# Second attention: maxima from 32-row strips with four heads side by side, and normalisations divided between ScalarE and GpSimd

### What is the reference?

```python
def _L0_attn_ref(x, Wq, Wk, Wv, Wo):              # 8 heads of 64, T = 1024 tokens, causal
    ...
    scores = jnp.einsum('bhqd,bhkd->bhqk', q, k) * scale
    scores = jnp.where(causal[None, None], scores, -jnp.inf)
    probs = jax.nn.softmax(scores, axis=-1)
    attn = jnp.einsum('bhqk,bhkd->bhqd', probs, v)
    return attn.transpose(0, 2, 1, 3).reshape(b, t, H * D) @ Wo.T

def _L0_ffn_ref(x, ...):                          # 4 groups of 256 tokens, 8 heads of 16
    for e in range(e_cnt):
        xn = _layernorm(x[:, e * n:(e + 1) * n, :], norm_w, norm_b)
        m = d // 2 ** e                           # group e reads 128, 64, 32, 16 features
        xm = xn[..., :m]                          # q, k, v of this group from xm
        ...
    attn = jax.nn.softmax(jnp.einsum('bhqd,bhkd->bhqk', q, k) * scale, axis=-1)
    attn_out = jnp.einsum('bhqk,bhkd->bhqd', attn, v)
    outs.append(attn_out[:, sl, :m] @ o_w[:m, :m].T + o_b[:m] + x[:, sl, :])   # padded to 128

x = x + _layernorm(_L0_attn_ref(_layernorm(x), Wq, Wk, Wv, Wo))
x = x + _layernorm(_L0_ffn_ref(_layernorm(x), ...))
```

### What was edited?

The `max2` product now reads only 32 of the 128 rows: the strip that holds a head's high key terms, at an offset of its own for each of the four heads of a group. The four heads follow each other directly in TensorE's order, each into a bank of its own, and the scheduler starts such a set when four banks are open, by its model. The high and low key terms of odd heads change places, and the rows for the maxima and their marks move accordingly. The normalisations compute mean and variance by an aggregate operation on VectorE, scale and shift on GpSimd, and apply them to two tiles on ScalarE and two on GpSimd; that of the projection reads PSUM and is applied on VectorE, without ScalarE's copy. The residual of the second layer goes from VectorE to ScalarE and GpSimd, and one of two clearings of the first attention's operands from GpSimd to VectorE. The scheduler's durations, its priorities (a long table, `PULL`, not shown) and three settings are new, so that the order of the first attention changes too. ScalarE runs one exponential on one element before its first other work.

```diff
+def strip_of(h, part):
+
+    return 2 * D2 * (h % 4 ^ part)
+
+
+def mark_row(pair, b):
+
+    return 2 * D2 * (b if pair else 2 + b)
...
-    return [("max2", a, b, h, qb) for h in range(4 * g, 4 * g + 4) for qb in range(HT)] + [("top2", a, b, g)]
+    return [("max2", a, b, h, qb) for qb in range(HT) for h in range(4 * g, 4 * g + 4)] + [("top2", a, b, g)]
...
+def side_of(item):
+
+    if item[0] == "max2" and item[3] % 4 == 0:
+        return 2
+    return int(item[0][:4] != "unit")
+
+
+def boost_of(item):
+
+    return 1000.0 if item[0] == "max2" and item[3] % 4 else 0.0
 
...
-                    side = p[0][0][:4] != "unit"
                     open_banks = sorted(bank_free)
-                    start = max(start, open_banks[RESERVED if side else 0])
+                    start = max(start, open_banks[(0, RESERVED, max(RESERVED, 3))[side_of(p[0])]])
                 turned = e == "P" and mode_of(p[0]) != mode
-                key = (start, STAY * turned - behind[p])
+                key = (start, STAY * turned - behind[p] - (boost_of(p[0]) if e == "P" else 0.0))
...
-SLACK, RESERVED, STAY = 1.59, 0, 341.5
+SLACK, RESERVED, STAY = 0.82, 1, 508.7
...
-        def tiles_of(n):
-            buffers = {"x": (x1, ya), "proj": (ya, ya), "y": (x1, xn), "xn": (x1, xn), "f": (xn, xn)}
+        def tiles_of(n, c):
+            buffers = {"x": (x1, ya), "y": (x1, None), "xn": (x1, xn), "f": (ya, ya), "resid": (x1, ya), "proj": (None, ya)}
             src, dst = buffers[n]
+            if n == "proj":
+                m = bank_of(("oproj", c))
+                return lambda t: m[:, (t - HT * c) * P:(t - HT * c + 1) * P], lambda t: dst[:, t, :]
             return lambda t: src[:, t, :], lambda t: dst[:, t, :]
...
-                        sp.dma_start(dst[2 * D2 * k:2 * D2 * k + 2 * D2, 4 * g + h, :], src[rows, part, :])\
+                        to = strip_of(h, k)
+                        sp.dma_start(dst[to:to + 2 * D2, 4 * g + h, :], src[rows, part, :])\
...
-                    row = TERMS + 32 * c
                     sp.wait_ge(cleared, after("cleared", item))
-                    sp.dma_start(ks[c][row:row + 1].bitcast(F32), ones[:, 0:32]).then_inc(ones_placed[c], 16)
+                    for h in range(0, H2, 2):
+                        row = mark_row(h // 2 % 2, c)
+                        sp.dma_start(ks[c][row:row + 1, h:h + 2].bitcast(F32), ones[0:32, 0:32]).then_inc(ones_placed[c], 16)
...
-                    row = TERMS + 32 * b
-                    sp.dma_start(qs[a][row:row + 1, 4 * g:4 * g + 4, :].bitcast(F32),
-                                 mrow2[:, TOPS2.index(item) % 2, :].bitcast(F32)).then_inc(maxrow2[a, b, g], 16)
+                    for pair in range(2):
+                        row, h = mark_row(pair, b), 4 * g + 2 * pair
+                        sp.dma_start(qs[a][row:row + 1, h:h + 2, :].bitcast(F32),
+                                     mrow2[2 * HT * pair:2 * HT * pair + 2 * HT, TOPS2.index(item) % 2, :].bitcast(F32))\
+                            .then_inc(maxrow2[a, b, g], 16)
...
+                    strip = slice(strip_of(h, 0), strip_of(h, 0) + 2 * D2)
                     if h % 4 == 0 and qb == 0:
                         pe.wait_ge(stacked2[a, "q", g], STACKED2)
                         pe.wait_ge(stacked2[b, "k", g], STACKED2)
-                        pe.wait_ge(ones_placed[b], 16)
-
-                    last = mm(m[:, :], qs[a][:, h, qb * P:(qb + 1) * P], ks[b][:, h, :], start=True, stop=True)
+
+                    last = mm(m[:, :], qs[a][strip, h, qb * P:(qb + 1) * P], ks[b][strip, h, :], start=True, stop=True)
...
-                if k == "norm":
-                    _, n, c = item
-                    src, dst = tiles_of(n)
-                    which = int(n != "y")
-                    act.wait_ge(pow_done, after("pow_done", ("stats", stats_for(n), c)))
+                if k in ("norm", "resid"):
+                    n, c = (item[1], item[2]) if k == "norm" else ("resid", item[1])
+                    src, dst = tiles_of(n, c)
+                    which = int(n != "resid")
+                    act.wait_ge(pow_done, after("pow_done", ("stats", "y" if k == "resid" else stats_for(n), c)))
                     if (n, c) == ("xn", 0):
 
                         act.wait_ge(ones1_placed[1], 16)
-                    for t in range(HT * c, HT * c + HT):
+                    for t in range(HT * c + (2 if k == "norm" else 0), HT * c + HT):
                         last = nc.scalar.activation(dst(t), src(t), ACT.Identity, scale=rstd[:, which, t:t + 1],
                                                     bias=shift[:, which, t:t + 1])
                     last.then_inc(evac_done, 1)
...
             def power(item):
                 _, n, c = item
                 pool.wait_ge(vec_done, after("vec_done", item))
-                which = slice(int(n != "y"), 2)
-                add(rstd[:, which, tiles(c)], var[:, which, tiles(c)], neghalf[:, which, tiles(c)], ALU.pow)\
+                which, ts = slice(int(n != "y"), 2), tiles(c)
+                forms = [(0, 1.0, EPS), (1, 1.0 + EPS, EPS * EPS)] if n == "y" else [(1, 1.0, EPS)]
+                for k, times, plus in forms:
+                    nc.gpsimd.tensor_scalar(var[:, k, ts], moments[:, ts, 1], times, plus, ALU.mult, ALU.add)\
+                        .then_inc(pow_done, 1)
+                nc.gpsimd.tensor_scalar(lowmean[:, ts], moments[:, ts, 0], -1.0, 0.0, ALU.mult, ALU.add)\
                     .then_inc(pow_done, 1)
+                pool.wait_ge(pow_done, after("pow_done", item) - 2)
+                add(rstd[:, which, ts], var[:, which, ts], neghalf[:, which, ts], ALU.pow).then_inc(pow_done, 1)
                 pool.wait_ge(pow_done, after("pow_done", item) - 1)
-                m = mean[:, int(n != "y"):int(n != "y") + 1, tiles(c)]
-                add(shift[:, which, tiles(c)], rstd[:, which, tiles(c)],
-                    m if n != "y" else m.to_broadcast([P, 2, HT]), ALU.mult).then_inc(pow_done, 1)
+                m = lowmean[:, ts].unsqueeze(1)
+                add(shift[:, which, ts], rstd[:, which, ts], m.to_broadcast([P, 2, HT]) if n == "y" else m, ALU.mult)\
+                    .then_inc(pow_done, 1)
+
+            def normp(item):
+                _, n, c = item
+                src, dst = tiles_of(n, c)
+                pool.wait_ge(pow_done, after("pow_done", ("stats", stats_for(n), c)))
+                if (n, c) == ("xn", 0):
+
+                    pool.wait_ge(ones1_placed[1], 16)
+                for t in range(HT * c, HT * c + 2):
+                    nc.gpsimd.tensor_scalar(dst(t), src(t), rstd[:, 1, t:t + 1], shift[:, 1, t:t + 1], ALU.mult, ALU.add)\
+                        .then_inc(tiles_done, 1)
+
+            def resid(item):
+                c = item[1]
+                pool.wait_ge(evac_done, after("evac_done", item))
+                for t in (HT * c, HT * c + 2):
+                    w = width(t)
+                    y = ya[:, t:t + 2, 0:w]
+                    add(y, y, ob_bc[:, 0:w].unsqueeze(1).to_broadcast([P, 2, w]), ALU.add).then_inc(tiles_done, 1)
 
             def blank():
-                pool.wait_ge(pow_done, after("pow_done", ("stats", "x", 1)))
-                nc.gpsimd.memset(qq[D1:P, :, :, 1, :].bitcast(F32), 0.0).then_inc(blanked, 1)
+                pool.wait_ge(tiles_done, after("tiles_done", ("normp", "x", 0)))
+                nc.gpsimd.memset(k1[D1:P, :, :, 1, :].bitcast(F32), 0.0).then_inc(blanked, 1)
                 pool.wait_ge(blanked, 1)
...
             def stats(ch, n, c):
-                ts = tiles(c)
-                for t in range(ts.start, ts.stop):
-                    last = V.bn_stats(st[:, t, :], tiles_of(n)[0](t))
+                ts = range(HT * c, HT * c + HT)
+                src = tiles_of(n, c)[0]
+                for t in ts:
+                    last = V.bn_stats(st[:, t, :], src(t))
                 last.then_inc(link, 1)
                 ch.wait()
-                V.tensor_tensor(sums[:, ts, :], st[:, ts, 1:3], st[:, ts, 4:6], ALU.add)
-                V.tensor_tensor(diff[:, ts], st[:, ts, 1], st[:, ts, 4], ALU.subtract).then_inc(link, 1)
-                ch.wait()
-                V.tensor_scalar(mean[:, int(n != "y"), ts], sums[:, ts, 0], -0.5, None, ALU.mult)
-
-                forms = [(0, 1.0, EPS), (1, 1.0 + EPS, EPS * EPS)] if n == "y" else [(1, 1.0, EPS)]
-                for k, times, plus in forms:
-                    V.tensor_scalar(vpart[:, k, ts], sums[:, ts, 1], times / E, plus, ALU.mult, ALU.add)
-                V.tensor_tensor(diff2[:, ts], diff[:, ts], diff[:, ts], ALU.mult).then_inc(link, 1)
-                ch.wait()
-                for k, times, _ in forms:
-                    last = V.scalar_tensor_tensor(out=var[:, k, ts], in0=diff2[:, ts], scalar=0.25 * times,
-                                                  in1=vpart[:, k, ts], op0=ALU.mult, op1=ALU.add)
-                return last
-
-            def normalise(c):
```

(111 more changed lines are left out.)

41 lines of the change are left out of this document (21 added, 20 removed), and 54 rows, old and new, of tables (PATH, PULL).

### What does the profiler show before the change?

How to read it: one execution, slowest core, us unless ns; L and a number is a source line. 1 busy time by engine, 2 the same in 40 slices (tenths; PEclk the granted TensorE clock), 3 DMA queues, 4 the chain that set the end, 5 groups by cost and what they waited for, 6 DMA issues and landing times.

```text
span 339.1 us, 6634 instructions; the slowest of 8 cores (336.4 to 339.4 us)
## 1 busy us (share of the span) xinstructions
PE 295.6 (87%) x1612; PEld 190.2 (56%) x1612; DVE 244.8 (72%) x465; ACT 156.7 (46%) x312; POOL 139.1 (41%) x153
## 2 busy tenths in 40 slices
PE   3729989999999996989999947999999999999930
PEld 3728877867757865745657444554445545545430
DVE  1375878788789559879529986768889877785362
ACT  1534423432344163253345115756576667668631
POOL 6444449446759549499878913000000000000011
PEclk9787999999999998999999997899999999999985
DMA  5924876650340430062110220034200000000010
GB/s 129 275 49 113 210 188 146 144 135 6 94 97 0 95 93 0 3 162 54 38 46 19 64 55 11 0 87 98 70 2 1 4 1 1 3 1 3 0 32 31
DMA packets 15259, 21.68 MB, mean 64 GB/s; under 512 B 3244, under 2 KB 6764, under 8 KB 15224
## 3 DMA queue, kind: packets, MB, share of 16 engines
q1 hardware_dynamic: 15224, 21.27, 26.1%
HBM read 3.81 MB, written 0.52 MB: 13 GB/s over the span
## 4 chain that ended last, share of the span: by engine, by line
PE 62%; DVE 12%; DMA 6%; issue 6%; ACT 5%; POOL 3%; SPq 3%; DVEq 0%; ACTq 0%; POOLq 0%
PE ring L936 10%; PE attn L952 9%; PE ring L1039 9%; PE attn L926 7%; PE ring L989 5%; PE ring L906 4%; DMA ot<-wqk_dram 4%; PE ring L907 4%; PE ring L977 3%; DMA steps<-hilo 2%; PE ring L1021 2%; DVE ot L1401 2%; DVE mx L1451 2%; PE ring L910 2%; ACT probs L1098 2%
## 5 line engine op out<-in xcount | busy, mean ns | idle before, releaser
L1098 ACT ACTIVATE probs<-ring 128x512 f32<-128x512 f32 (+1 forms) x208 | 108.5, 589 | 74.4 <-PE ring L910 30.4
L1451 DVE TENSOR_REDUCE mx<-ring 128x1 fp32r<-128x512 f32 x128 | 79.5, 683 | 16.7 <-PE ring L1039 16.3
L1251 POOL TENSOR_TENSOR rstd<-var,neghalf 128x4 f32<-128x4 f32 (+1 forms) x8 | 9.4, 1170 | 142.2 <-DVE var L1327 142.2
L1220 POOL TENSOR_TENSOR probs<-probs 128x256 f32<-128x256 f32 (+2 forms) x64 | 57.8, 924 | 10.8 <-ACT probs L1098 4.6
L926 PE MATMUL attn<-probs,v 128*64 128x512 f32 (+3 forms) x192 | 35.5, 497 | 0.8 <-DVE ot L1406 0.6
L1233 POOL TENSOR_TENSOR rqk<-rtmp 128x256 f32<-128x256 f32 x32 | 24.9, 789 | 25.9 <-DVE rtmp L1364 23.0
L952 PE MATMUL attn<-probs,v 128*32 128x512 f32 x256 | 35.0, 618 | 0.6 <-ACT probs L1098 0.5
L1387 DVE TENSOR_REDUCE mx<-ring 128x1 f32<-128x512 f32 x64 | 32.8, 579 | 3.1 <-PE ring L989 3.1
L1401 DVE RECIPROCAL ot<-ring 128x256 f32<-128x256 f32 x16 | 27.3, 1733 | 9.3 <-PE ring L1004 9.3
L1364 DVE TENSOR_TENSOR rtmp<-ring,rope 128x512 f32<-128x512 f32 x32 | 21.4, 683 | 7.9 <-PE ring L977 6.5
L989 PE MATMUL ring<-k,steps 128*128 128x512 f32 (+2 forms) x64 | 23.2, 379 | 1.8 <-DMA steps<-hilo 1.5
(11 more groups left out here) (132 smaller groups left out, 543.8 us busy)
## 6 DMA issues: line engine op xcount, KB each, us to landing
steps<-hilo SPq DMA_DIRECT2D x24, 256.0 KB, 3.9
steps<-hilo SPq DMA_DIRECT2D x24, 128.0 KB, 3.6
k<-hilo SPq DMA_DIRECT2D x8, 256.0 KB, 3.4
steps<-hilo SPq DMA_DIRECT2D x32, 64.0 KB, 2.0
rope<-rope_in_dram SPq DMA_DIRECT2D x2, 512.0 KB, 9.7
k<-hilo SPq DMA_DIRECT2D x8, 128.0 KB, 3.7
k<-hilo SPq DMA_DIRECT2D x16, 64.0 KB, 2.0
qs<-hilo SPq DMA_DIRECT2D x16, 64.0 KB, 2.0
```

Of the source, the lines that this page charges most:

```text
L1098: nc.scalar.activation(probs[:, SLOT_OF[u], c0:c1], bank_of(item)[:, c0:c1], ACT.Exp, scale=SCALE1 if item[0] == "unit1" else SCALE2).then ...
L1220: add(a[:, q0:], a[:, q0:], probs[:, SLOT_OF[u], c0:c0 + HALF - q0], ALU.add).then_inc(sum_done, 1)
L1451: last = V.tensor_reduce(mx2[:, a, b, HT * h + qb:HT * h + qb + 1], m[:, :], AX_X, ALU.max)
```

### How long did it take before?

| what | value |
|---|---|
| median of 3 runs | 342.2 us (341.04 to 344.23) |
| the profiled execution's own time | 343.04 us |
| its span, slowest core | 339.4 us |
| TensorE busy | 295.6 us, 87% |
| VectorE busy | 244.8 us, 72% |
| ScalarE busy | 156.7 us, 46% |
| GpSimd busy | 139.1 us, 41% |
| chain that ended last | TensorE 62%, VectorE 12%, DMA 6%, issue 6%, ScalarE 5%, GpSimd 3% |
| `max2` reductions on VectorE | 128, from 182.5 to 304.1 us |

### What was predicted before the run?

The prediction took TensorE to bound the second attention. From 342.2 us it took 6 for that stage and 4.5 for the normalisations, giving 331.7; it predicted 331.5 us, range 323 to 340.

### Did it help?

Change in run time: +2.6%.

The changed kernel takes 351.59 us (median of 4 runs, 350.01 to 351.95), against 342.7 us (341.04 to 344.23) for the kernel before: the ratio is 1.0255, with a 95% interval from 1.0217 to 1.0293. It is slower by 8.9 us. The profiled execution took 351.8 us and its slowest core's span is 350.3 us (the eight cores 346.4 to 350.3). In some executions of the experiments, whichever kernel ran, the cores of one or both dies show a granted clock of 0.81 in place of 1.00 and take longer; where that happened, the text goes by the other cores, called undisturbed.

A forecast was written before the change was run, and what follows sets the result against it.

The forecast's parts named there:

- TensorE bounds the second attention: Second attention, kernel before: TensorE is the limit, working 79.4 of 80 us from 220 to 300 us, VectorE 64.8.
- A 32-row product costs 0.1 us instead of 0.23, 16.6 us in all: Second attention's 128 products for maxima: four side by side, 0.13 us less each, 16.6 us off TensorE, not all gained.
- Sets of four need four of six banks, with a bubble near 0.5 us, so 3.0 us a set, and the stage gains 6 us: Second attention: 29 sets at 2.5 + 0.5 us make 87, other VectorE work about 10, against some 103; 6 counted.
- The prediction's own rival: Second attention: sets stall TensorE waiting for the fourth bank, 0.3 us lost per set over 32 sets, 347 us; slower 0.09.
- The normalisations save 4.5 us: Serial normalisation chains: projection pair about 2 us less per half, first and last 0.8 each, less some 0.3 at a time.

### Why was the prediction wrong?

The prediction was 331.5 us with a range of 323 to 340, and the kernel took 351.6, against 342.2 to 342.7 before.

**The main cause** of the 8.9 us is a pair of losses ahead of 250 us, both of which leave TensorE at 1.2 instead of 2.4 GHz. First, in the new order a VectorE copy starts 0.4 us after two GpSimd clearings and is held until they end, 6.86 us instead of 0.43; TensorE stands idle for 6.15 us and runs the following projection in 5.9 us at the lower clock. Second, the clock falls again near 219 us. With the maxima made from 32-row products the cores then spend 21 to 30 us at 0.50 before 256 us; with whole products in the same order it is 10 to 14 us. With the copy written as another operation alone the kernel took 349.9 us, with whole products for the 48 maxima of that stretch alone 348.9 us, with both 342.6 us in the one undisturbed execution. That is 9.0 us, as much as the change lost. Neither alone shows it: after the copy edit one core of an execution finished in 340.8 us and another in 347.4, by how long each stayed at the low clock.

The share of each loss by itself can't be given, since they hide each other. That 32-row products hold the clock down is shown by exchanging them; why the chip does so is not shown.

**TensorE bounds the second attention.** Right, for the kernel before: 79.4 of 80 us. In the changed kernel TensorE waits in this stage, also at the full clock: 45.0 of 50 us.

**A 32-row product costs 0.1 us instead of 0.23, 16.6 us in all.** This held for sets of four in a row, one product of each of four heads, but the freed time was not gained. Timeline of the changed kernel, then of the same order with whole products, both at the upper clock (L1090 the maxima, L985 the scores):

```profile
267.99 0.51 PE L1090 MATMUL ring<-k,steps 32*128 32x512 f32 x4
268.42 0.73 PE L985 MATMUL ring<-qs,steps 128*128 128x512 f32 x2
```

```profile
270.51 1.19 PE L1090 MATMUL ring<-k,steps 128*128 128x512 f32 x4
271.54 0.88 PE L985 MATMUL ring<-qs,steps 128*128 128x512 f32 x3
```

From the first maximum to the first score it is 0.43 us against 1.03. The score behind the strips holds TensorE 0.1 us longer than one behind whole products (0.33 us from its start to the next one's, against 0.23). So a set of four saves 0.5 us, as the prediction's 4 x 0.13 has it. The price holds only in such sets: with strips and scores alternating each took 0.43 us, and 0.72 at the lower clock, and the kernel 439 us. The Trainium skill, page "TensorE: Matmul & The Clock Gate", section "Measured speedup vs the span model", gives 3.07 times for four products of 32 rows and 512 columns. This case's trace has 0.93 / 0.43 = 2.2 times, and that is what counts here.

**Sets of four need four of six banks, with a bubble near 0.5 us, so 3.0 us a set, and the stage gains 6 us.** This is the term of the sum that failed. The direction was right, that sets cost waits, but the wait is larger than the time that the strips free. The chain of waits has a reduction of 0.69 us and 0.35 us of hand-over in a cycle, about 1 us. The time from the start of the 67th product for maxima to that of the 123rd, 14 sets at the full clock, takes it apart; the cores of a run agree within 0.2 us:

| kernel | us for 56 products for maxima | per four |
|---|---|---|
| before | 45.8 | 3.27 |
| new orders, whole products, alternating with scores (undisturbed cores) | 48.2 | 3.44 |
| new orders, whole products, four in a row | 54.9 | 3.92 |
| changed: four in a row, 32 rows | 50.1 | 3.58 |

Putting four in a row costs 6.7 us here and the 32 rows give back 4.8; the rest of the new orders costs 2.4. A set takes 3.58 us where 3.0 was forecast and 3.27 was had. Some 64 of the 128 products lie behind 250 us in the kernel before and in the one with both edits, so by estimate the stage loses 64 x 4.3 / 56 = 4.9 us there instead of gaining 6. The prediction's own rival, sets that stall TensorE for 0.3 us each, has the size of this loss per set right (0.31); slower was given a chance of 0.09, too little.

**The normalisations save 4.5 us.** Largely right where it can be read. From the last projection product to the transposed tiles' evacuation the second half takes 13.1 us instead of 15.5; the scaling of two tiles on ScalarE takes 0.88 us beside 0.90 on GpSimd, instead of 1.65 for four, and the scaling of the projection on VectorE 1.37 instead of a 0.58 copy and 1.65. From the last probability product to the end it is 16.7 us instead of 17.8. With the stall and the low stretch undone the undisturbed cores reach the evacuation at 210.0 to 211.0 us, against 212.0 to 215.4 before, with 24 more probability products behind them. The slower pace of the sets then takes that back, and the end is at the old time.

**What the prediction did not ask.** It took the rest of the kernel as unchanged, though the scheduler's priorities were new, so that every engine's order was. This is the other step that failed, and the larger one against the kernel before: the two losses above, 9.0 us together, had no term. The parts add up, by estimate, to 342.7 - 3.5 (normalisations, as read) + 4.9 + 9.0 = 353.1 us, against 351.6 measured; the 1.5 us between are not placed. There was no term for the clock, though the table of slices already showed it falling after short waits in the kernel before, and none for VectorE and GpSimd getting in each other's way, though the kernel before already shows it. Its timeline near 17 us:

```profile
15.99 0.69 DVE L1370 TENSOR_TENSOR wqk_lo<-ot,qs 128x512 fp32r<-128x512 f32 x1 [2.92 <-ACT qs L1114]
16.52 1.80 POOL L1262 MEMSET steps<- 64x2048 f32 x1
...
17.74 0.68 DVE L1435 CAST identr<-ident 128x128 fp32r<-128x128 f32 x1
```

The two-input operation runs beside GpSimd's clearings at its usual 0.69 us, while a small copy that begins at 17.74 us ends at 18.42, just after the clearing's end at 18.32; in the changed kernel, with no clearing beside it, that copy takes 0.16. And at 195.88 us a 512-column copy took 1.63 us in the same situation. Whoever reorders such a kernel can read there what the next order may hit. The Trainium skill, page "SBUF — State Buffer", section "SBUF: two separate sides", calls the shared port pair of VectorE and GpSimd "an exclusive lock, not a bandwidth split"; on VectorE's side it is taken by operations in a two-port mode, and by those with two SBUF inputs only against a GpSimd operation that reads SBUF. By that rule the trace agrees: the copy waited for 6.86 us, and the two-input maximum put in its place took 0.69 us beside the same clearings, which read nothing. Beside GpSimd's two-input operations, which do read, two of the eight copies so written took 1.68 and 1.11 us, and as plain copies in the changed kernel 1.45 and 0.88.

### What carries over to other kernels?

Before a change of order is costed, look for copies on VectorE that may land behind long GpSimd clearings, and write such a copy as a two-input operation. Beside the clearings here it was not held (0.69 us); beside GpSimd operations that read it was (1.68 us), so there it is no remedy. Give every stretch in which TensorE will wait a price in granted clock, not only in idle time. Row strips pay only in sets: a strip between whole products made both dearer here. And count the PSUM banks that a set takes at once against those that the engine behind it frees; here that cost more than the strips gave. When an edit that removes a visible stall gives almost nothing, compare the cores of one execution before dropping the theory: a second loss may be eating it.

### What did the runs show of the hardware?

- A copy of 128x512 float32 on VectorE that starts during a GpSimd clearing lasts until the clearing's end (6.86 us); a two-input maximum or subtraction does not (0.69 us). Beside a two-input operation of GpSimd the maximum took up to 1.68 us.
- Products over 32 rows and over 128 rows in turn take 0.43 us each at 2.4 GHz and 0.72 us at 1.2 GHz, against 0.23 us for 128-row products in turn. Four strips in a row take 0.43 us together at 2.4 GHz.
- TensorE, busy 49.96 of 50 us with that mixture, stayed at a granted clock of 0.50 on a core for that whole stretch. On another core it fell from 1.00 to 0.50 near 289 us, though TensorE was busy without a gap, 4.00 of 4 us in each window around it.
- In the same order, 32-row products instead of 128-row ones for the maxima lengthen the time at 0.50 between 216 and 256 us from 10 to 14 us to 21 to 30.
- Cores of one execution of the same program differ by 6.6 us (340.8 and 347.4), and the slower one is at the lower clock for 30 us between 216 and 256 us, the faster one for 17.
